# Counting stage of a fused GNN kernel: first row tile's load ahead of the edge columns, its statistics inside the span-bound chain, edge-column arithmetic behind the weight halves

**Profiler page.** How to read it: one execution, slowest core, us unless ns; L and a number is a source line. 1 busy time by engine, 2 the same in 40 slices (tenths; PEclk the granted TensorE clock), 3 DMA queues, 4 the chain that set the end, 5 groups by cost and what they waited for, 6 DMA issues and landing times. The chain is left out here.

```text
span 1643.9 us, 24312 instructions
## 1 busy us (share of the span) xinstructions
PE 1493.2 (91%) x7515; PEld 1263.7 (77%) x7516; DVE 656.7 (40%) x1335; ACT 435.7 (27%) x675; POOL 425.1 (26%) x532
## 2 busy tenths in 40 slices
PE   4999979999999999999999997799942899979996
PEld 3677757777788777777788886799942799979995
DVE  8777721000321500004535653565537315443411
ACT  3222221000221300002103111355531436443421
POOL 1000001111158722224221001335222224323322
PEclk9999989999999999999999998899965899989998
DMA  5354484334474554455424111243340848776343
GB/s 171 123 148 137 124 247 166 106 105 130 140 242 151 192 182 156 130 155 162 141 87 127 50 37 49 82 141 114 109 139 23 284 83 242 198 221 165 78 84 80
DMA packets 66640, 226.07 MB, mean 138 GB/s; under 512 B 21113, under 2 KB 21965, under 8 KB 64415
## 3 DMA queue, kind: packets, MB, share of 16 engines
q1 hardware_dynamic: 48344, 159.45, 30.9%
q0 software_dynamic: 9856, 35.66, 9.2%
q10 hardware_dynamic: 8388, 30.29, 5.7%
HBM read 148.40 MB, written 76.97 MB: 137 GB/s over the span
## 5 line engine op out<-in xcount | busy, mean ns | idle before, releaser
L818 PE MATMUL dense_own<-wh,dense_xt 128*125 128x512 f32 x480 | 192.0, 400 | 0.0
L819 PE MATMUL dense_own<-wl,dense_xt 128*125 128x512 f32 x480 | 189.8, 395 | 0.0
L820 PE MATMUL dense_own<-wh,dense_xt 128*125 128x512 f32 x480 | 189.6, 395 | 0.0
L337 DVE TENSOR_TENSOR dense_y<-dense_own,dense_mean 125x512 f32<-125x512 f32 x40 | 25.8, 685 | 324.3 <-PE dense_own L380 307.3
L378 PE MATMUL dense_own<-wh,dense_xt 128*125 128x512 f32 x320 | 127.7, 399 | 7.2 <-DMA dense_xt<-xt 7.2
L379 PE MATMUL dense_own<-wl,dense_xt 128*125 128x512 f32 x320 | 126.8, 396 | 0.0
L380 PE MATMUL dense_own<-wh,dense_xt 128*125 128x512 f32 x320 | 126.8, 396 | 0.0
L1890 PE MATMUL att_acc<-gh,att_ph 125*125 125x342 f32 x300 | 98.0, 327 | 14.0 <-DVE att_pl L1827 14.0
L820 PEld LDWEIGHTS dense_own<-wh,dense_xt 128*125 128x125 f32 x480 | 89.0, 185 | 22.9
L818 PEld LDWEIGHTS dense_own<-wh,dense_xt 128*125 128x125 f32 x480 | 88.9, 185 | 21.8
L819 PEld LDWEIGHTS dense_own<-wl,dense_xt 128*125 128x125 f32 x480 | 89.1, 186 | 21.5
(11 more groups left out here) (319 smaller groups left out, 3413.6 us busy)
## 6 DMA issues: line engine op xcount, KB each, us to landing
dense_xt<-xt SPq DMA_DIRECT2D x20, 1000.0 KB, 5.7
expert_up_raw<-in_gate_up_t SPq DMA_DIRECT2D x16, 1056.0 KB, 5.0
xt<-neigh_xt SPq DMA_DIRECT2D x10, 1000.0 KB, 5.9
xt<-dense_xt SPq DMA_DIRECT2D x10, 1000.0 KB, 4.1
dense_x<-x SPq DMA_DIRECT2D x20, 448.0 KB
const_raw<-in_w_self ACTq DMA_DIRECT2D x16, 512.0 KB, 7.2
expert_down_raw<-in_down_t SPq DMA_DIRECT2D x16, 512.0 KB, 10.3
expert_up_raw<-in_gate_up_t SPq DMA_DIRECT2D x8, 704.0 KB, 8.8
```

The costliest lines, as they stand in the source:

```text
L818: pe.matmul(d.own[u][j][0:P, :], d.xt[u][:, 0, k, :], d.wh[:, k, cols], start=k == 0, stop=False)
L819: pe.matmul(d.own[u][j][0:P, :], d.xt[u][:, 0, k, :], d.wl[:, k, cols], start=False, stop=False)
L820: return pe.matmul(d.own[u][j][0:P, :], d.xt[u][:, 1, k, :], d.wh[:, k, cols], start=False, stop=k == K - 1)
```

**Timings so far.**

| what | value |
|---|---|
| time, median of 3 (lowest to highest) | 1649.66 us (1648.0 to 1651.54) |
| profiled execution: its own time | 1645.61 us |
| span of its profile | 1643.9 us, 24312 instructions |
| PE busy | 1493.2 us, 91% of the span |
| DVE busy | 656.7 us, 40% |
| ACT busy | 435.7 us, 27% |
| POOL busy | 425.1 us, 26% |
| granted TensorE clock, mean | 0.955 |

**Computes.**

```python
# x: (1250, 1024) f32; src, dst: (21250,) int32, sorted by dst
x = x + sage(layernorm(x), src, dst, W_self0, W_neigh0, b0, W_self1, W_neigh1, b1)
x = x + tensor_train_ffn(layernorm(x))
x = x + graph_attention(layernorm(x), W, a, src, dst)
x = x + top2_of_8_experts(layernorm(x))

def sage(x, ...):                       # first of its two layers
    agg  = segment_sum(h[edge_src], edge_dst)      # = counts @ h
    mean = agg / max(degree, 1)
    return h @ W_self + mean @ W_neigh + b
```

**Patch.** SP asks for the first row tile directly after the edge chunks, ahead of the edge columns, and for the second row tile behind them. On DVE the first tile's statistics move up to the point before the wait for the turned chunk ends, so into the middle of the span-bound chain. The edge columns are only converted to float (straight into `column_no` and `row_no`) behind that chain; the ten comparisons and sums that turn them into tile and column numbers move behind the last `split` and use two of the `row_in` tiles as scratch. `apply(0)` comes ahead of the bounds' copy, `turn(0)` ahead of `split(2)`, and the second tile's statistics and normalization go between later splits. The instructions are the same in number and shape.

```diff
-        src = local("src", [128, COLUMNS])
-        dst = local("dst", [128, COLUMNS])
-        tile_no = [local(f"tile_no{i}", [128, COLUMNS]) for i in range(2)]
...
             sp.dma_start(chunks_i[:, :, :], edges_dst_chunks).then_inc(chunks_loaded, 16)
+            load_x(0, 0)
             sp.dma_start(src_i[:, :], edges_src_cols).then_inc(cols_loaded, 16)
             sp.dma_start(dst_i[:, :], edges_dst_cols).then_inc(cols_loaded, 16)
-            for t in range(2):
-                load_x(t, t)
+            load_x(1, 1)
             tiles(sp, step)
...
             then(dve.tensor_copy(base[:, :], base_i[:, :]), False)
+            stats_of(0, 0, 0)
             dve.wait_ge(ends_up, 4)
...
             dve.wait_ge(cols_loaded, 32)
-            then(dve.tensor_copy(src[:, :], src_i[:, :]), False)
-            then(dve.tensor_copy(dst[:, :], dst_i[:, :]))
-            then(dve.tensor_scalar(tile_no[1][:, :], src[:, :], float(P), None, ALU.is_ge))
-            for k in range(2, T):
-                then(dve.scalar_tensor_tensor(tile_no[k % 2][:, :], src[:, :], float(k * P), tile_no[1 - k % 2][:, :], ALU.is_ge, ALU.add))
-            last_tile = tile_no[(T - 1) % 2]
-            then(dve.scalar_tensor_tensor(column_no[:, :], last_tile[:, :], -float(P), src[:, :], ALU.mult, ALU.add), False)
-            then(dve.scalar_tensor_tensor(row_no[:, :], dst[:, :], float(T), last_tile[:, :], ALU.mult, ALU.add), False)
...
-            stats_of(0, 0, 0)
+            then(dve.tensor_copy(column_no[:, :], src_i[:, :]), False)
+            then(dve.tensor_copy(row_no[:, :], dst_i[:, :]))
+            apply(0, 0)
             dve.wait_ge(packed_up, 1)
             dve.tensor_copy(bounds[:, :], counted[1][0:1, 0:WINDOWS]).then_inc(bounds_ready, 1)
             split(0)
             split(1)
-            apply(0, 0)
-            stats_of(1, 1, 0)
+            turn(0, 0)
             split(2)
             split(3)
-            turn(0, 0)
+            stats_of(1, 1, 0)
+            split(4)
+            split(5)
             apply(1, 1)
-            for k in range(4, K):
-                split(k)
+            split(6)
+            split(7)
+            tile_no = row_in[1:3]
+            then(dve.tensor_scalar(tile_no[1][:, :], column_no[:, :], float(P), None, ALU.is_ge))
+            for k in range(2, T):
+                then(dve.scalar_tensor_tensor(tile_no[k % 2][:, :], column_no[:, :], float(k * P), tile_no[1 - k % 2][:, :], ALU.is_ge, ALU.add))
+            last_tile = tile_no[(T - 1) % 2]
+            then(dve.scalar_tensor_tensor(column_no[:, :], last_tile[:, :], -float(P), column_no[:, :], ALU.mult, ALU.add), False)
+            then(dve.scalar_tensor_tensor(row_no[:, :], row_no[:, :], float(T), last_tile[:, :], ALU.mult, ALU.add), False)
             need(n[0])
```

More of the change, by code:

```diff
@@ L1328, in _, with split @@
             need = lambda count: dve.wait_ge(step_done, count)
+            def split(k):
+                dve.wait_ge(w_high, k + 1)
+                dve.tensor_tensor(wl[:, k, :], w_raw[:, k, :], wh[:, k, :].bitcast(F32), ALU.subtract).then_inc(w_low, 1)
             dve.wait_ge(const_made, 1)
@@ L1356, in _ @@
             dve.wait_ge(cols_loaded, 32)
-            then(dve.tensor_copy(src[:, :], src_i[:, :]), False)
-            then(dve.tensor_copy(dst[:, :], dst_i[:, :]))
-            then(dve.tensor_scalar(tile_no[1][:, :], src[:, :], float(P), None, ALU.is_ge))
-            for k in range(2, T):
-                then(dve.scalar_tensor_tensor(tile_no[k % 2][:, :], src[:, :], float(k * P), tile_no[1 - k % 2][:, :], ALU.is_ge, ALU.add))
-            last_tile = tile_no[(T - 1) % 2]
-            then(dve.scalar_tensor_tensor(column_no[:, :], last_tile[:, :], -float(P), src[:, :], ALU.mult, ALU.add), False)
-            then(dve.scalar_tensor_tensor(row_no[:, :], dst[:, :], float(T), last_tile[:, :], ALU.mult, ALU.add), False)
-            def split(k):
-                dve.wait_ge(w_high, k + 1)
-                dve.tensor_tensor(wl[:, k, :], w_raw[:, k, :], wh[:, k, :].bitcast(F32), ALU.subtract).then_inc(w_low, 1)
-            stats_of(0, 0, 0)
+            then(dve.tensor_copy(column_no[:, :], src_i[:, :]), False)
+            then(dve.tensor_copy(row_no[:, :], dst_i[:, :]))
+            apply(0, 0)
             dve.wait_ge(packed_up, 1)
```

**After the run.** The edit hardly moved the run time (+0.34%).

| | before | after |
|---|---|---|
| time, median of 19 runs (lowest to highest) | 1649.18 us (1646.09 to 1651.54) | 1654.14 us (1652.51 to 1659.42) |
| ratio of after to before, 95% interval | | 1.0034 [1.0026, 1.0042] |
| profiled execution: time, span | 1645.61 us, 1643.9 us | 1657.52 us, 1655.8 us |

The change makes the kernel slower by 5.0 us in the medians. (The ratios here are estimates of their own from these runs, so they differ a little from the quotient of two medians, here 1.0030.) The two profiled executions stand 11.9 us apart in time, because the one of before lies 3.6 us under its median and the one of after 3.4 us above; so the profile is read for the counting stage, and the times come from the medians.

What follows compares the result with a forecast made beforehand. The prediction took DVE's stream up to the fourth window's one-hots to bound the first 50 us. New waits of 2.4 and 0.3 us (2.7) less 1.56 us removed gave about 1.1 us later: 1650.8 us, range 1647.3 to 1654.0.

Steps and rivals of the forecast that it cites:

- the stretch: The first 50 us, up to DVE's one-hot tiles of the fourth window, for which PE sat idle 2.64 us at 48.4 us.
- 6 were forecast: PE's first products begin some 6 us earlier, as tile 0's normalization moves from 18.4 to about 13 us; gain not kept.
- The row that the prediction named for it: Profile row for 36 to 40 us, with DVE busy 3.94 of 4.00 us, taken to show DVE as the full engine.
- the three waits of 0.62, 0.46 and 0.48 us: DVE's prologue idle before the bounds, for the edge columns and for the first tile's normalization; 1.56 us in all removed.
- 2.4 us of new idle time: DVE stands still after about 5.6 us until the first row tile lands, at 7 to 9 us, likeliest near 8.
- The small low-half wait: On DVE, the low half of tile 0 waits for ACT, perhaps 0.3 us more.
- the prediction's own bad case: The first row tile lands only at 10 us, which would cost 3 us instead.
- "Same": The outcome that the time stays the same, chance 0.72, against faster 0.13 and slower 0.15.

**Why the prediction was wrong.**

The main cause: the change moves an instruction that waits for a 500 KB transfer into the middle of DVE's in-order stream, and the transfer lands 4.43 us after DVE gets there. DVE writes the one-hot tiles that PE waits for, so the first of them comes 4.40 us later (34.54 us against 30.14), and the kernel takes 1654.14 us instead of 1649.18. Moving that instruction alone, with nothing else of the change, cost 1.0039 in time (there the row tile comes behind the edge columns and the wait is 7.80 us); moving it back behind the span-bound chain, with the rest of the change kept, left 1.0009. The runs in a table; "late" is against the kernel before, and "tile 1" is ACT's high half of tile 1's first product:

| kernel | DVE's wait for the first row tile | first one-hot late by | tile 1 late by | ratio of times |
|---|---|---|---|---|
| changed, statistics moved behind the span-bound chain | 1.29 us | 1.59 us | 1.38 us | 1.0009 [0.9998, 1.0021] |
| changed, later weights held back until the row tile has landed | 3.38 us | 3.44 us | 2.15 us | 1.0023 [1.0012, 1.0034] |
| as changed | 4.43 us | 4.40 us | 3.27 us | 1.0034 [1.0026, 1.0042] |
| before, with only the statistics moved into the chain | 7.80 us | 6.03 us | 6.72 us | 1.0039 [1.0025, 1.0053] |
| before, one long DVE instruction ahead of the one-hots | none | 4.39 us | 4.05 us | 1.0022 [1.0011, 1.0033] |
| before, thirteen short copies ahead of the one-hots | none | 4.43 us | 3.10 us | 1.0010 [1.0000, 1.0019] |
| before, thirteen tiny instructions where DVE stands still anyway | none | 0.20 us early | 0.71 us early | 0.9985 [0.9976, 0.9994] |

A longer wait goes with a longer time, but the size of the loss is held less firmly than its cause: a pure delay of the same length cost 1.0022 in one run and 1.0010 in another. The last row is the control for the thirteen copies: against it they cost 1.0025. Where the statistics alone were moved, PE's own first products came 6.03 us late too, so that late one-hots suffice is shown by the rows that delay DVE without a wait.

Point by point:

- *What bounds the stretch.* Said: the length of DVE's stream up to the fourth window's one-hots, not PE. Right. PE's first products started 4.25 us earlier (6 were forecast) and PE still waited 2.53 us for that window's one-hots; and a delay put on DVE alone, with PE's start about as before (23.57 against 24.11 us), cost 1.0022. The row that the prediction named for it, DVE busy 3.94 of 4.00 us between 36 and 40, does not show it by itself: PE is busy 4.00 of 4.00 in the same row. What shows it are PE's waits for one-hots behind that.
- *What the change gives.* Said: the three waits of 0.62, 0.46 and 0.48 us on DVE disappear. Right, all three are gone from the trace.
- *What the change costs.* Here the prediction failed. The step, as it put it: half a megabyte "needs by my estimate some 2.5 us at half that rate and more to land, so 7 to 9 us, likeliest near 8", hence 2.4 us of new idle time. It measured 10.02 us and 4.43 us. The estimate let the row tile's bytes start when the edge chunks had landed, at 3.7 us. The trace shows none of them before 5.35 us: the request was issued at 1.40, but between 3.5 and 5 us the weights' queue had all 16 engines. This start, 1.65 us later than assumed, is most of the miss of 2.0 us. Then both queues moved 0.25 MB each between 6.5 and 8 us; that sharing was in the estimate, which took half the rate, and with the later weights held back the tile still landed only at 9.03 us. Why the row tile starts late is not shown. Its first packets came when the first quarter of the weights was almost through (1.00 of 1.05 MB), also with the later weights held back, and so did those of the edge columns before the change; no run put the row tile's request ahead of that quarter.
- *What was left out.* The small low-half wait was said as 0.3 us and measured 0.36. Not in the sum were 0.45 us in which tile 1's normalization waits for GpSimd, and 0.58 us more of gap ahead of the first one-hots (1.23 us against 0.65). So even the prediction's own bad case, a landing at 10 us for 3 us, was 1.26 us short on DVE: 4.4 + 0.3 - 1.56 = 3.14 us against 4.40. In its own terms: 1.14 forecast, 2.03 more for the wait, 0.06 for the low half and 1.03 for the two terms left out make 4.26.
- *From the late one-hots to the end.* The prediction carried the delay of the one-hots into the time unchanged. The 4.40 us became 4.02 at the start of tile 1's first product and 3.27 at its high half, because tile 1's first products ran at the upper clock level, 2.4 GHz, almost at once (granted clock 0.94 between 56 and 60 us, against 0.69 between 52 and 56 before; the first took 0.48 us, against 0.77 and 0.63 us for the first two before). In the profiled execution 1.5 us more were lost at 172 us: after two waits of PE for one-hots of 0.92 and 1.03 us the granted clock was 0.57 for 4 us, the lower level (1.2 GHz) for most of it, where the kernel before kept 1.00 after waits of 0.91 and 1.02. That makes 4.81 us at the last tile, beside 5.0 us in the medians. Whether every execution of the changed kernel loses those 1.5 us was not measured; of the other delayed kernels' profiles some show such stretches, one or two, and those with the statistics behind the chain and with the thirteen copies show none.
- *The direction.* An end later by 1.1 us was forecast, and it came later by 5.0 us, 0.14 us above the stated range. "Same" had a chance of 0.72; the loss is small, 0.3%, but its interval excludes no change. The mechanism was right: DVE waits for the row tile, the one-hots come late, PE waits for them. One term of its sum, the wait, was about half its size (2.4 against 4.43 us), and two small ones were missing.

The Trainium skill, page "DMA: Bandwidth & Descriptors", section "Queues, rings and completion order", says that each DMA engine goes round-robin between the queues that have work, a packet at a time. The trace agrees where both queues move: 61 packets and 0.25 MB for either queue between 6.5 and 8 us. Before that it shows no taking of turns: from 3.5 to 5 us all 148 packets were the weights', with the row tile's request issued at 1.40. Whether the row queue had work for the engines by then the trace does not tell. The same page's section "Anatomy of one DMA" gives, for transfers on GpSimd's path, a fixed cost of about 2 us, most of it behind the last byte. This transfer went through SP's queue, and here more than that passed ahead of the first packet: issued at 1.40 us, nothing of the tile moved up to 5.35.

**What to carry to other kernels.**

In an engine's in-order stream an early instruction that waits for a transfer holds up all that stands behind it: put it where the engine would otherwise arrive after the landing, and leave work that needs nothing from memory ahead of it. Read the landing from packet rows of each queue, not from the size and the mean rate: a queue can move nothing for microseconds after its request was issued. And starting the busiest engine earlier gains nothing where its next input comes from another engine's stream.

**What was not expected of the hardware.**

- Thirteen tiny instructions put into DVE's idle time ahead of everything made the kernel faster, 0.9985 [0.9976, 0.9994], and tile 9 came 2.02 us earlier; the gain grows by 0.3 to 0.6 us at every second tile up to tile 7 (0.72 us at tile 2, 1.33 at tile 4, 1.67 at tile 6, 1.99 at tiles 7 and 8). In the loop, PE's six longer waits for DVE's one-hots fell from 6.1 to 4.8 us. That the position of DVE's loop in its program does it is a guess; it was not tried with other numbers of instructions. It means that an experiment that adds instructions to delay something needs a control with the same number of instructions and no delay.
- PE waits for one-hots of about 1 us were followed by a low granted clock in some executions (0.57 over 172 to 176 us after the change) and not in others (1.00 in the same window before, after waits of the same length).
